# Moving the fill of the sorted rows, the sort constants and the block offsets in a fused attention and expert kernel

### What does this kernel compute?

```python
x = x + attention0(layernorm(x), ctx, mask)        # 16 heads of 8, rope, 4 batches of 256 tokens, D = 128
x = x + experts0(layernorm(x))                     # softmax router, top 6 of 40; 32 experts run, 8 pass x through
x = x + attention1(layernorm(x), ctx, pad)         # one head of 128
x = x + experts1(x)                                # 8 experts, hidden 256, one for each token:
    xn  = rms_norm(x) * scale
    ids = argmin(dist2(xn, centroids))             # the token's expert
    a, g = split(xn @ up_w[ids]); y = (a * silu(g)) @ down_w[ids]
```

### What was edited?

Three edits that share the sort:

- The fill of `row_blocks` leaves `stack_batch(3)`'s place. SP issues it after the last `maxrow_batch`, behind a wait for the last exponential of attention 0.
- `sortc` gets a buffer of its own and is loaded before the fill, without a wait. The copy to `before16` moves to group 0's `norm2`, behind the last normalization; the copy of the token numbers moves behind `x4` in group 1's `norm3`. What still needs `raw` waits for the last split (`wsplit` 24).
- `rank` writes `place_i` straight from the reduction (a maximum of one nonzero entry and zeros, in place of a sum and a copy). PE loads all 22 block offsets in two calls ahead of the loop, after `weight_ready`, and the loop has no loads.

```diff
-        sortc = raw_flat[:, 4 * ROW:4 * ROW + SORT_COLS]
+        sortc = sb("sortc", [P, SORT_COLS])
...
-                        if b == 3:
-                            sp.dma_start(row_blocks, fill.to_broadcast([BLOCKS * P, ROW])).then_inc(filled, 16)
...
-            sp.wait_ge(whi_ready, 24)
-            sp.wait_ge(wsplit, 24)
-            sp.dma_start(sortc, sort).then_inc(in_sort, 16)
+            sp.dma_start(sortc[:, :], sort).then_inc(in_sort, 16)
+            sp.wait_ge(exps_done, A_SLOTS)
+            sp.dma_start(row_blocks, fill.to_broadcast([BLOCKS * P, ROW])).then_inc(filled, 16)
             sp.wait_ge(rows_out, 64)
...
                         if b == 1:
-                            pool.wait_ge(in_sort, 16)
+                            pool.wait_ge(wsplit, 24)
...
                     last.then_inc(normed, 1)
+                    if b == 0:
+                        dve.wait_ge(in_sort, 16)
+                        nc.vector.tensor_copy(before16[:, :], sortc[:, 0:P])
                     dve.wait_ge(normed, 2 * B + b + 1)
...
                     dve.wait_ge(rms_ready, b + 1)
                     if b == 1:
-                        dve.wait_ge(in_sort, 16)
-                        nc.vector.tensor_copy(before16[:, :], sortc[:, 0:P])
-                        nc.vector.tensor_copy(row_tok[:, :, 2 * D], sortc[:, SORT_TOKEN:SORT_TOKEN + 4])
+                        dve.wait_ge(wsplit, 24)
                     for t in range(4):
...
                     last.then_inc(x4_ready, 1)
+                    if b == 1:
+                        nc.vector.tensor_copy(row_tok[:, :, 2 * D], sortc[:, SORT_TOKEN:SORT_TOKEN + 4])
...
-                    then(nc.vector.tensor_reduce(so_place, so_mine, AX.X, ALU.add))
-                    nc.vector.tensor_copy(place_i[:, :], so_place).then_inc(place_ready, 1)
+                    nc.vector.tensor_reduce(place_i[:, :], so_mine, AX.X, ALU.max).then_inc(place_ready, 1)
...
-            def weight_at(which, j, top):
-                return pe.value_load(weight_i[0:1, which, j:j + 1], min_val=0, max_val=top)
-
+            def weights_at(which, top):
+                return nc.values_load_multi_w_load_instructions(weight_i[0:1, which, :], engines=(mybir.EngineType.PE,),
+                                                                min_val=0, max_val=top)[1]
+
+            up_at, down_at = weights_at(0, (E1 - 1) * UP_W), weights_at(1, (E1 - 1) * DOWN_W)
             pe.wait_ge(hidden_ready, N_DENSE)
             x_turned(0)
             x_turned(1)
-            up_at, down_at = {}, {}
-            up_at[0] = weight_at(0, 0, (E1 - 1) * UP_W)
             for i in range(BLOCKS + 2):
                 if i < BLOCKS:
-                    block_up(i, up_at.pop(i))
-                    down_at[i] = weight_at(1, i, (E1 - 1) * DOWN_W)
-                    if i + 1 < BLOCKS:
-                        up_at[i + 1] = weight_at(0, i + 1, (E1 - 1) * UP_W)
+                    block_up(i, up_at[i])
```

More of the change, by code:

```diff
@@ L274, in build @@
         so_n, so_first, so_end = so[:, 248:256], so[:, 256:264], so[:, 264:272]
-        so_place, so_expert = so[:, 272:276], so[:, 276:276 + BLOCKS]
+        so_expert = so[:, 276:276 + BLOCKS]
         in_x, in_x1, in_xrest, in_ctx0, in_ctx, in_qkw, in_small, in_ident, in_rope, in_ropek, in_mask, in_rows, in_pad, in_late = (
@@ L1502, in _ @@
                 if i >= 2:
-                    block_down(i - 2, down_at.pop(i - 2))
+                    block_down(i - 2, down_at[i - 2])
                 if i + 2 < BLOCKS:
```

### Where does the old version spend its time?

The page is one execution under the profiler, slowest core; times in us unless marked ns, Lnnn a source line. Parts: engine busy times, 40 slices in busy tenths (PEclk is TensorE's granted clock), DMA queues, the critical chain, the costliest instruction groups (busy, mean ns, idle before and its releaser), DMA issues.

```text
span 351.6 us, 4706 instructions
## 1 busy us (share of the span) xinstructions
PE 284.1 (81%) x1525; PEld 179.0 (51%) x1525; DVE 218.6 (62%) x519; ACT 153.6 (44%) x277; POOL 150.2 (43%) x173
## 2 busy tenths in 40 slices
PE   3648899899946989887889988987998996827782
PEld 1323354345412545464657755766775674614451
DVE  4715696556651565578696586478678468723763
ACT  1100034554421467654744655853455943313441
POOL 6365033131210243229378773366546256540344
PEclk9999999999975799999999999999899998966997
DMA  6799918138992102020201020100000000024100
GB/s 195 221 127 216 207 51 214 29 90 153 92 67 74 31 33 62 2 60 2 60 0 62 0 62 0 42 19 0 0 4 0 0 20 0 0 73 159 40 13 11
DMA packets 13272, 21.86 MB, mean 62 GB/s; under 512 B 1709, under 2 KB 9841, under 8 KB 12736
## 3 DMA queue, kind: packets, MB, share of 16 engines
q1 hardware_dynamic: 10976, 14.46, 21.3%
q10 hardware_dynamic: 1728, 6.29, 6.3%
q0 software_dynamic: 544, 0.81, 0.7%
HBM read 18.32 MB, written 5.11 MB: 67 GB/s over the span
## 4 chain that ended last, share of the span: by engine, by line
PE 43%; DMA 18%; DVE 16%; POOL 7%; issue 6%; ACT 5%; SPq 4%; ACTq 0%; DVEq 0%; POOLq 0%
PE psum L1170 38%; DMA qk_scratch<-parts 6%; DMA big<-maxrow 5%; DMA ctxk<-ctx_tok 3%; DVE early L1103 2%; DVE early L1109 2%; DVE xn L971 2%; DMA pvT<-mask_k 2%; POOL big L582 1%; DMA big<-qk_scratch 1%; ACT early L735 1%; PE psum L1450 1%; PE psum L1213 1%; DVE stats L798 1%; DVE negmax L1084 1%
## 5 line engine op out<-in xcount | busy, mean ns | idle before, releaser
L1084 DVE TENSOR_REDUCE negmax<-psum 128x4 f32<-128x1024 f32 x32 | 39.1, 1222 | 33.8 <-PE psum L1170 33.7
L1170 PE MATMUL psum<-xs,ws 128*128 128x512 f32 x192 | 55.4, 424 | 0.0
L1103 DVE TENSOR_TENSOR early<-early,psum 128x512 f32<-128x512 f32 x48 | 32.7, 682 | 34.8 <-ACT early L735 34.7
L697 ACT ACTIVATE early<-psum 128x1024 f32<-128x1024 f32 x32 | 32.7, 1023 | 42.7 <-PE psum L1170 42.6
L735 ACT ACTIVATE early<-psum 128x512 f32<-128x512 f32 x48 | 28.7, 599 | 48.2 <-PE psum L1170 48.1
L582 POOL TENSOR_TENSOR parts<-early,parts 128x512 fp32r<-128x512 f32 x24 | 30.9, 1288 | 41.0 <-ACT parts L727 40.9
L1170 PE MATMUL psum<-big 32*128 32x256 f32 (+1 forms) x256 | 36.5, 368 | 14.3 <-DMA big<-maxrow 8.0
L1170 PE MATMUL psum<-maskb,id 128*128 128x512 bf16 x128 | 44.8, 437 | 2.1 <-DVE negmax L1084 1.9
L1170 PEld LDWEIGHTS psum<-big 32*128 32x128 f32 (+1 forms) x256 | 22.0, 212 | 47.6 <-issue 31.4
L1170 PEld LDWEIGHTS psum<-xs,ws 128*128 128x128 f32 x192 | 35.6, 191 | 7.6 <-issue 1.0
L1109 DVE TENSOR_TENSOR early<-early,psum 128x512 f32<-128x512 f32 x48 | 33.0, 687 | 3.6 <-POOL big L582 1.6
(11 more groups left out here) (227 smaller groups left out, 504.8 us busy)
## 6 DMA issues: line engine op xcount, KB each, us to landing
raw<-experts ACTq DMA_DIRECT2D x12, 512.0 KB, 3.8
big<-qk_scratch SPq DMA_DIRECT2D x24, 128.0 KB
qk_scratch<-parts SPq DMA_DIRECT2D x16, 128.0 KB, 2.8
row_blocks<-fill SPq DMA_DIRECT2D x1, 1452.0 KB, 23.8
early<-row_blocks SPq DMA_DIRECT2D x1, 1056.0 KB, 5.6
big<-qk_scratch SPq DMA_DIRECT2D x16, 64.0 KB
early<-sel SPq DMA_DIRECT2D x2, 512.0 KB, 8.2
ropet<-rope SPq DMA_DIRECT2D x2, 256.0 KB, 5.2
```

The lines of the kernel that those rows point to most:

```text
L697: nc.scalar.activation(probs[:, t % 4, :, :, :], psum[:, b_bank(t):b_bank(t) + 2, :].rearrange("p r (k q) -> p r k q", k=QT), ACT.Exp).the ...
L1084: nc.vector.tensor_reduce(negmax[:, b % 2, :, :].rearrange("p t (r j) -> p r t j", r=2)[:, :, :, j], psum[:, bank:bank + 2, :].rearrange(" ...
L1103: nc.vector.tensor_tensor(sg[:, n % 2, :], sg[:, n % 2, :], psum[:, 2 + n % 2, :], ALU.mult).then_inc(up_read, 1)
L1170: return nc.tensor.matmul(o, w, r, start=start, stop=stop, skip_group_check=True)
```

### How long did it take before?

| | |
|---|---|
| median of 3 runs | 355.5 us (353.4 to 361.3) |
| profiled execution | 353.4 us, span 351.6 us |
| busy: PE, DVE, ACT, POOL | 81%, 62%, 44%, 43% of the span |
| mean granted TensorE clock | 0.94 of full |
| DMA | 21.86 MB; SP's queue 21.3% of 16 engines' span, ACT's 6.3% |
| weight loads into `raw`, median of 12 | 3.8 us from issue to landing |
| the chain that ended last | PE 43%, DMA 18%, DVE 16%, POOL 7%, ACT 5% |

### Faster or slower?

New time over old: 0.967, so faster.

The changed kernel took 342.6 us (median of 4, 342.1 to 345.7) beside 355.8 us for the kernel before on the same chip: ratio 0.967, 95% interval 0.9585 to 0.9755, so faster. The forecast of 337.5 us was some 5 us too low. The time is that of the rival in which the loads outlast the wait (342.7); that the two meet to 0.1 us is chance, since the loads cost less than that rival's 5.7 us and slow stretches of the clock made up for it. Runs in a disturbed state are left out of every ratio, but not out of the medians and ranges.

The account below looks back on a forecast made before the run. The prediction took PE, with its waits, to bound the kernel. Terms of -8.0 - 4.0 - 0.4 - 1.2 - 0.3 - 3.3 + 0.5 = -16.7 us made 353.4 into 336.7, or 338.8 as median; it said 337.5, range 333 to 344.

Parts of the forecast that it names:

- the rival in which the loads outlast the wait: Before the first block: loads at 0.5 us each start it 5.7 us late, 342.7 us in all; chance 0.20.
- The 22 loads ahead: Loads ahead of the loop run during PE's 5.29 us wait for sorted rows: +0.5 us, ends 0 and +5.7.
- The stall and its clock: Attention 0: PE's wait for maxima queued behind the fill goes, -8.0 us, and the slow clock after it, -4.0 us.
- the -4.0: Attention 0: gain in us from PE's slow clock behind the stall going away, between 3.4 and 5.1.
- The fill beside the dense units: Fill issued after the last exponential: ScalarE's weight load beside it stays hidden with 0.9 us to spare; 0, bounds to +2.
- norm3's copies: Group 1's `norm3`: `x4` still waits for GpSimd's subtractions, so removing two copies gives -0.4 us; ends 0 and -2.4.
- The clock behind norm3: Group 1: with PE's idle time as in group 0, six matmuls behind it run faster; -1.2 us.
- The place: Before the first scatter: `place_i` straight from the reduction lets POOL issue it earlier; -0.3 us, at most 0.9.
- The loop: Block loop: without loads PE's issue waits at the transposes mostly go; -3.3 us, ends -1.5 and -4.2.
- The moved stall: Dense units: a fill landing 5 us later makes ScalarE and PE wait and the clock fall; 345 us, chance 0.10.
- the slower end: Dense units: the fill runs at half its old rate and ScalarE waits 24 us for weights; 365 us, chance 0.03.
- the maxima slow by themselves: Attention 0: the small maxima transfers are slow without the fill, so stall and clock stay; 349.5 us, chance 0.04.

Follow-up runs that it names:

- experiment 10: Changed kernel with run-time range checks on the eleven up offsets alone (22 checks, 2 loads); 338.5 us in one run.
- experiment 3: Changed kernel with the fill back in its old place, behind the stack reads of the last batch; 353.1 us, ratio 0.9998.
- experiment 5: Kernel before with only the fill moved behind the attention's last exponential; 340.9 and 342.6 us in the two runs that count for a ratio.
- experiment 4: Changed kernel with both copies of the sort constants ahead of `x4` in group 1's `norm3` again; 345.0 us, ratio 0.9678.
- experiment 7: Changed kernel without range checks, with the four scatters ahead of GpSimd's last subtraction; 338.0 us, ratio 0.9553.
- experiment 2: Changed kernel with the two loads ahead of the loop, without their run-time range checks; 337.9 us, ratio 0.9533.
- experiment 8: Changed kernel without range checks, with twenty small copies put into ScalarE's program ahead of the loop; 339.1 us in one run.
- experiment 1: Changed kernel with the 22 block offsets loaded one by one in the loop, as before; 342.1 us, ratio 0.9679.
- experiment 6: Changed kernel with both calls that load the eleven offsets made twice, with their checks (88 checks, 4 loads); 353.1 us in one run.
- experiment 9: Changed kernel without range checks, with the place made by a sum and a conversion copy, as before; 340.1 us in one run.
- experiment 11: Changed kernel without range checks, with each load of eleven offsets made twice (four loads, no checks); 338.6 us in one run.

### Why the prediction missed

**The 22 loads ahead: +0.5, measured +4.4. This is the step that failed.** The prediction priced the loads by the waits that the loop showed and took the low end, "near the 0.3 us that PE shows", hoping that a call for eleven values would be cheap. It left out the checks, and with them more than half of the work. Two loads and 44 checks are 2 x 2.2 + 44 x 0.14 = 10.6 us. The waits of PE in the changed kernel (9.96) and in experiment 10 (6.88) lie 0.6 us under such sums: the loads start a little before PE has drained its matmuls, as the prediction said. So the wait for the rows covers the two loads (4.4 - 0.6 = 3.8 of 5.7 us) and some 13 checks; the other 31 are 4.4 us. The high end of the bound, 0.5 us a value or 11 us in all, came out right: the weight loads stop 1.0 us for a pair, while PE itself was idle for 0.6 of it. That it did is partly luck, since it took no account of checks or of what a call saves. All of this stood in the trace of the kernel before, in the list of its load's line:

```profile
L1482 PEldq TENSOR_LOAD <-weight_i x22: 294/302/598, 318.1 to 341.7; - x22
L1482 PEldq FUSED_REGOPS  x22: 151/151/165, 318.6 to 342.1; - x22
L1482 PEldq SEQ_ASSERT  x22: 18/18/28, 318.8 to 342.3; - x22
```

A load of one value takes 0.30 us there (0.6 at the longest, so 22 loads of 0.6 us each, the prediction's 13.2 us, are not borne out), and a pair of checks stands behind each. A call for eleven is cheaper, 4.4 / 22 = 0.20 us a value, but each value keeps its 0.29 us of checks.

**The stall and its clock: -12.0, measured -12.75.** Right in mechanism, by experiments 3 and 5. The size holds for this pair of executions. In experiment 3 the same stall of 8.1 us ended in a first silu at 146.53 in place of 149.63; there the clock was 1.00 at 112 to 116 us. From the B matmuls at 83.03 us, just ahead of the fill, to the first silu it is 66.6 us in the kernel before, 63.9 in experiment 3, and 54.1 in each of the eleven traces with the fill moved. So the stall and its clock cost 12.5 and 9.8 us, of which the clock 4.4 and 1.6: the -4.0 was near one execution and not a fixed price. (With the fill moved the first silu stands anywhere from 136.5 to 141.7 us; that spread arises ahead of the fill's old place and is none of its doing.) In times the fill's move was worth 353.1 - 342.6 = 10.5 us (experiment 3) to 12 (experiment 5).

**The fill beside the dense units: 0, right,** by 0.5 us. The wait order that the prediction read in the old rows, a load on another queue that lasts until the fill has ended, held here to 0.4 us.

**norm3's copies: -0.4, measured -0.43** (2.84 for 3.27 us of wait; 3.27 again in experiments 4 and 5). Group 0 was the right model.

**The clock behind norm3: -1.2, measured -0.3, and wrong as a rule.** The prediction took it from one pair of rows, with the idle time as the cause. From PE's wait to the last down matmul the traces have 14.8 to 14.9 us where the clock didn't fall, 16.0 to 16.3 in most where it did, and 19.1 in experiment 3, where it was 0.50 to 0.64 from 292 to 304 us (experiment 7, whose last down matmuls are put off, is left out). So 1.2 us was a common size, and 4.3 occurs. And the idle time doesn't decide it: the clock fell behind 3.27 us (before, experiment 5) and not behind 3.27 (experiment 4), and behind 2.84 it fell in the changed kernel and experiments 2, 3, 7 and 8, and did not in 1, 6, 9, 10 and 11. Such a term belongs in the range, not in the sum.

**The place: -0.3.** From the subtraction's start to the landing the traces give 11.79 us before and 11.62 after, and experiments 2 and 9 a difference of 0.3. The two halves were not foreseen: the first scatter gains 0.73, the third loses 0.43 (it takes 1.38 us in place of 0.96; why stays open).

**The loop: -3.3, measured -3.2.** The issue waits at the transposes are gone. From the first block to the last scatter the three traces with loads inside have 29.5 to 29.8 us, the ten with loads ahead 25.4 to 27.1, median 26.3: -3.3. The size is right, its working is not: three blocks of the changed kernel, from 317.48 to 321.84 us, take 4.36 us, 1.45 each with PE busy throughout, so the 1.73 us of busy time was no lower bound. The block with one of ScalarE's stops (below) takes 2.85, and so the size comes out all the same.

**The rivals.** The first happened, with 4.4 of its 5.7 us, and with the checks as its larger part. The moved stall and the slower end did not, nor were the maxima slow by themselves.

### What carries over to other kernels?

A value loaded into a register is work in the issuing engine's program that no busy time shows, though the list of its source line does: count the load and every run-time check beside it, and compare their sum with the wait that is to hide them. An initialising transfer belongs where nothing behind it in its queue, nor a load on another queue, has to land soon; here one line of order was worth 3%. A slow-clock stretch seen in one execution is a range, not a saving.

### What did the runs show of the hardware?

- **The clock.** At norm2 of group 0 PE waits 2.76 or 2.77 us in every trace, behind the same matmuls. In four (before, experiments 3, 9 and 11) it goes on at full speed and reaches norm3 26.8 to 26.9 us later; in the other nine the clock falls (0.57 at 200 to 204 us in the changed kernel) and it takes 28.3 to 28.5. The fill's place doesn't decide it (9 and 11 have it moved). In experiments 5 and 11 alone it also falls behind a wait of 1.65 us at 154 us, which costs 1.0 to 1.2 us. What decides it stays open.
- **ScalarE stops** for 1.1 to 1.5 us once or twice in the fast loop, with its operand ready for at least the last 0.7 us, at its 19th or 20th and its 31st to 33rd operation of the stage, in nearly all kernels with the loads ahead (experiments 4 and 6 have one of about 2 us); experiment 8 rules out a fixed place in its program, and the cause is open. One rival is untested: an 8 KB packet of an instruction queue (q14) starts shortly before many of these stops (at 319.67 and 328.97 us in experiment 2, whose stops begin at 320.25 and 328.59), so fetching may still take part. They are the largest unevenness left in the loop.
- **The fill behind the attention** takes 23.6 to 24.2 us for 1452 KB, as much as with the stacks' transfers beside it (23.8, and 24.7 in experiment 3): its neighbours were not what made it slow.
- **Register loads and their checks** are work of the engine that issues them: eleven values in one call 1.74 and 2.67 us, one value 0.30, a pair of run-time checks 0.29.
